# A two-layer transformer kernel: the order of the first items, and expert weights loaded in halves

### What does this kernel compute?

```python
# x (4, 256, 128), ctx (4, 512, 128), fp32; 16 heads of 64
x = x + L0_xattn(ctx, layernorm(x), ...)
x = x + L0_ffn(layernorm(x), w_gate, w_in, w_out)
x = x + L1_xattn(layernorm(x), ctx, ...)
x = x + L1_ffn(layernorm(x), ...)

def L0_xattn(ctx, lat, ...):
    c, l = layer_norm(ctx, ln_m_g, ln_m_b), layer_norm(lat, ln_l_g, ln_l_b)
    q = l @ Wq
    k, v = split(concatenate([c, l], axis=1) @ Wkv)        # 768 keys
    return softmax(q k^T / 8) v @ Wout                     # per head

def L0_ffn(x, ...):                                        # 8 experts, top 2, no activation
    for e in range(8):
        h = x @ w_in[e].T                                  # w_in (8, 512, 128)
        y = y + gates[:, e:e + 1] * (h @ w_out[e].T)       # w_out (8, 128, 512)
```

### What was edited?

In the first items, the statistics of batches 2 and 3 are taken ahead of the first maximum, and that of batch 2 ahead of the first query's low part. ACT copies the next query's high part between the two halves of items 0 to 2 and no longer behind both, and DVE's low part of it goes ahead of the high part of the next batch's keys. Batch 3's normalisation moves from ahead of item 2 to behind it. The weights of layer 0's experts are loaded as 32 transfers of 128 KB, one with each of the items 5 to 36, where they were 16 of 256 KB over the items 5 to 20.

```diff
--- before.py
+++ after.py
@@ -305,6 +305,15 @@
                     sp.dma_start_transpose(dst, phl[:, n % 2, j, :]).then_inc(probsT_landed[j][n % 2], 16)
 
             w_in_v = A["L0_ffn_w_in"].rearrange("e (t p) d -> p e t d", p=P)
+
+            def half_in(e, i):
+                t = slice(i * FT // 2, (i + 1) * FT // 2)
+                load(sp, w_in_sb[:, e, t, :], w_in_v[:, e, t, :], w_in_loaded)
+
+            def half_out(e, i):
+                f = slice(i * FF // 2, (i + 1) * FF // 2)
+                load(sp, w_out_sb[:, e, f], A["L0_ffn_w_out"][e][:, f], w_out_loaded)
+
             keys_back(0)
             for n in range(ITEMS):
                 probs_T(n)
@@ -312,10 +321,10 @@
                     keys_back((n + 1) // 2)
                 if n == B:
                     small_loads()
-                if B < n <= B + E:
-                    load(sp, w_in_sb[:, n - B - 1, :, :], w_in_v[:, n - B - 1, :, :], w_in_loaded)
-                if B + E < n <= B + 2 * E:
-                    load(sp, w_out_sb[:, n - B - E - 1, :], A["L0_ffn_w_out"][n - B - E - 1], w_out_loaded)
+                if B < n <= B + 2 * E:
+                    half_in((n - B - 1) // 2, (n - B - 1) % 2)
+                if B + 2 * E < n <= B + 4 * E:
+                    half_out((n - B - 2 * E - 1) // 2, (n - B - 2 * E - 1) % 2)
                 e = n - (ITEMS - 8)
                 if e in (0, 1):
                     load(sp, w1n[:, e, :, :], w1_v[:, e, :, :], w1_loaded[e])
@@ -377,9 +386,8 @@
             keys_rstd(0, 0, CT, 2)
             keys_rstd(1, 0, KT, 3)
             keys_rstd(2, 0, KT, 4)
+            keys_rstd(B - 1, 0, KT, B + 1)
             for n in range(ITEMS):
-                if n == 1:
-                    keys_rstd(B - 1, 0, KT, B + 1)
                 probs_low(n, 0)
                 if n < 2:
                     keys_low(n + 1, 0)
@@ -504,15 +512,14 @@
             for k in range(2):
                 normalise_keys(2, k, 4)
             for n in range(ITEMS):
-                if n == 2:
-                    for k in range(2):
-                        normalise_keys(B - 1, k, B + 1)
                 if LAG <= n < ITEMS - 1:
                     queries_high(n + 1)
                 exponentials(n, 0)
                 if n in pairs_AB:
                     pair_AB(pairs_AB[n])
                 probs_high(n, 0)
+                if n < LAG:
+                    queries_high(n + 1)
                 if n < 2:
                     keys_T(n + 1, 0)
                     keys_T(n + 1, 1)
@@ -524,10 +531,10 @@
                     attended_high(n - LAG)
                 exponentials(n, 1)
                 probs_high(n, 1)
-                if n < LAG:
-                    queries_high(n + 1)
-                    if n in pairs_T:
-                        pair_T(pairs_T[n])
+                if n == 2:
+                    pair_T(pairs_T[n])
+                    for k in range(2):
+                        normalise_keys(B - 1, k, B + 1)
 
             def w_out_T(e):
                 act.wait_ge(w_outT_made, e + 1)
@@ -815,8 +822,9 @@
             keys_high(0, 0, low=True)
             keys_high(0, 1, low=True)
             pair_AB_low(0)
+            key_stats(2)
             queries_low(0)
-            key_stats(2)
+            key_stats(B - 1)
             for n in range(ITEMS):
                 maximum(n, 0)
                 if LAG <= n < ITEMS - 1:
@@ -824,13 +832,11 @@
                 if n in pairs_AB:
                     pair_AB_low(pairs_AB[n])
                 maximum(n, 1)
+                if n < LAG:
+                    queries_low(n + 1)
                 if n < 2:
                     keys_high(n + 1, 0)
                     keys_high(n + 1, 1)
-                if n < LAG:
-                    queries_low(n + 1)
-                if n == 0:
-                    key_stats(B - 1)
                 if n in (3, 4):
                     keys_high(B - 1, n - 3)
                 if n >= LAG:
@@ -1304,8 +1310,8 @@
                               start=f == 0, stop=f == FT - 1)
                 last.then_inc(moe0_made, 1)
 
-            pe.wait_ge(w_in_loaded, 16 * E)
-            pe.wait_ge(w_out_loaded, 16 * E)
+            pe.wait_ge(w_in_loaded, 32 * E)
+            pe.wait_ge(w_out_loaded, 32 * E)
             pe.wait_ge(probs_ready, 2 * ITEMS)
             for n in range(ITEMS - 3, ITEMS):
                 for half in range(2):
```

### What did one profiled run look like?

One profiled execution on the slowest core, in us unless ns is written; L12 is line 12 of the kernel. 1 busy time (PEld: TensorE's weight loads), 2 busy tenths in 40 slices (PEclk: granted clock), 3 DMA queues, 4 the chain that ended last, 5 costly groups with the idle time before them and its releaser, 6 DMA issues.

```text
span 541.8 us, 11802 instructions
## 1 busy us (share of the span) xinstructions
PE 496.4 (92%) x4149; PEld 375.7 (69%) x4149; DVE 393.9 (73%) x1028; ACT 384.3 (71%) x748; POOL 250.1 (46%) x192
## 2 busy tenths in 40 slices
PE   5468979999999999999999999899899699999993
PEld 5236757777777777777777777795568586777763
DVE  4455746776676776776767776568978769999998
ACT  4668858899898898898998998735644644455461
POOL 4275646676677676766766776612610200000002
PEclk9669998999999999999999999998999979999998
DMA  7446899999988698897877799900000201111001
GB/s 197 104 98 136 139 209 232 195 250 231 204 175 171 152 174 135 167 183 162 156 168 164 161 212 184 206 1 0 3 1 1 78 1 40 41 41 39 1 2 39
DMA packets 225846, 65.73 MB, mean 121 GB/s; under 512 B 208656, under 2 KB 223360, under 8 KB 225792
## 3 DMA queue, kind: packets, MB, share of 16 engines
q1 hardware_dynamic: 223888, 64.37, 58.2%
q10 hardware_dynamic: 1904, 0.66, 0.5%
HBM read 12.58 MB, written 0.52 MB: 24 GB/s over the span
## 4 chain that ended last, share of the span: by engine, by line
PE 63%; DVE 10%; ACT 3%; issue 3%; DMA 2%; POOL 1%; DVEq 0%; ACTq 0%
PE ps L1214 16%; PE ps L1232 6%; PE ps L1234 6%; PE ps L1233 6%; PE ps L1142 3%; PE ps L1502 2%; PE ps L1503 2%; PE ps L1504 2%; PE ps L1487 2%; PE ps L1489 2%; PE ps L1488 2%; DMA ptT<-phl 2%; ACT probs L480 2%; PE ps L1303 1%; PE ps L1252 1%
## 5 line engine op out<-in xcount | busy, mean ns | idle before, releaser
L361 POOL TENSOR_TENSOR phl<-probs,phl 128x768 f16<-128x768 f32 x128 | 210.4, 1644 | 109.9 <-ACT phl L488 109.9
L791 DVE TENSOR_REDUCE neg_max<-ps 128x1 f32<-128x768 f32 x128 | 121.8, 952 | 47.5 <-PE ps L1214 47.3
L480 ACT ACTIVATE probs<-ps,neg_max 128x768 f32<-128x768 f32 x128 | 115.7, 904 | 11.8 <-DVE neg_max L791 7.1
L1214 PE MATMUL ps<-kv,qkh 128*128 128x512 f16 (+1 forms) x512 | 108.7, 336 | 13.6 <-ACT qkh L474 7.8
L488 ACT CAST phl<-probs 128x768 f16<-128x768 f32 x128 | 106.5, 832 | 11.3 <-DMA ptT<-phl 7.7
L1232 PE MATMUL ps<-ptT,kv 128*128 128x256 f16 x384 | 105.0, 273 | 5.3 <-issue 3.8
L1234 PE MATMUL ps<-ptT,kv 128*128 128x256 f16 x384 | 105.0, 273 | 0.0
L1233 PE MATMUL ps<-ptT,kv 128*128 128x256 f16 x384 | 105.0, 273 | 0.0
L356 POOL TENSOR_TENSOR rstd<-var_e,minus_half 128x4 f32<-128x4 f32 (+2 forms) x14 | 14.4, 1030 | 161.2 <-DVE var_e L721 148.6
L1214 PEld LDWEIGHTS ps<-kv,qkh 128*128 128x128 f16 x512 | 47.9, 100 | 36.1 <-ACT qkh L474 15.0
L1214 PE MATMUL ps<-kv,qkl 128*128 128x512 f16 (+1 forms) x256 | 64.8, 336 | 0.0
(11 more groups left out here) (185 smaller groups left out, 947.9 us busy)
## 6 DMA issues: line engine op xcount, KB each, us to landing
ptT<-phl SPq DMA_TRANSPOSE x128, 3.4
w_in_sb<-in_L_ffn_w_in SPq DMA_DIRECT2D x8, 256.0 KB, 3.5
mid<-in_L_ffn_w_out SPq DMA_DIRECT2D x8, 256.0 KB, 3.1
w1n<-in_L_ffn_w SPq DMA_DIRECT2D x8, 256.0 KB, 2.7
w2n<-in_L_ffn_w SPq DMA_DIRECT2D x8, 256.0 KB, 2.9
w<-in_L_xattn_Wkv SPq DMA_DIRECT2D x1, 896.0 KB, 6.4
ctx_sb<-in_ctx SPq DMA_DIRECT2D x3, 256.0 KB, 7.1
w<-in_L_xattn_Wq SPq DMA_DIRECT2D x1, 448.0 KB, 3.2
```

The costliest lines, as they stand in the source:

```text
L361: pool.tensor_tensor(lo, probs[:, j, :], hi, ALU.subtract).then_inc(probs_low_ready, 1)
L480: nc.scalar.activation(probs[:, j, :], S_PS[j][:, 0:NK], ACT.Exp, bias=neg_max[:, j:j + 1], accum_out=den[:, 2 * (n % 8) + j, :]).then_inc ...
L791: nc.vector.tensor_reduce(neg_max[:, j:j + 1], S_PS[j][:, 0:NK], op=ALU.max, axis=AX.X, negate=True).then_inc(max_ready, 1)
L1214: last = mm(S_PS[j][:, lo:hi], w[:, n % 2, q], keys[:, b, lo:hi], start=start, stop=w is qkl, skip_group_check=True)
```

### How fast was the old version?

| | us |
|---|---|
| time, median of 3 runs | 544.10 (543.54 to 544.72) |
| the profiled execution's own time | 543.58 |
| its span | 541.8 |
| PE busy | 496.4 (92%) |
| DVE, ACT, POOL busy | 393.9, 384.3, 250.1 |
| PE busy in 20 to 40 us, granted clock | 10.72, 0.67 |
| PE busy in 40 to 80 us, granted clock | 33.59, 0.96 |
| PE busy in 75 to 80 us | 2.10 of 5.00 |
| PE busy in 80 to 85 us, granted clock | 4.69, 0.66 |
| PE busy in 120 to 160, 160 to 200 and 200 to 240 us | 39.85, 39.85, 39.84 |

### What was predicted before the run?

PE was taken as full past 120 us, so only the start could give time: 2.8 us there plus 1.0 at the expert-load stall made 3.8, from 544.1 to 540.3 us, with 8 chances in 10 for 537.3 to 543.2.

### Did it help?

Run time went down by 2.6%.

| | before, us | after, us |
|---|---|---|
| median | 543.82 (541.77 to 544.72, 4 runs) | 529.56 (528.59 to 530.17, 4 runs) |
| ratio | | 0.9741, 95% interval 0.9710 to 0.9773 |
| span of the profiled execution | 541.8 | 528.0 |
| mean granted clock | 0.962 | 0.983 |

What follows compares the result with a forecast made beforehand.

Steps and rivals of the forecast that it cites:

- 2.8 at the start: First items: the earlier first exponential (about 2.3 us) and item 3's earlier query copy (0.5 us net) together give 2.8 us.
- 1.0 at the stall behind the first expert load: Transposes behind the first expert load: half the transfer takes 0.8 us off the stall, 0.2 us off the slow stretch.
- nothing past 120 us: Past 120 us PE is busy 39.85 of each 40 us, so later halves cost or bring nothing.
- The first exponential 2.3 us sooner: Before item 0's exponential: batch 2's statistics in DVE's idle time end ACT's normalisation about 2.3 us sooner; item 1's scores follow.
- Between items 1 and 2 the keys' low part on POOL, not the query, binds: Between items 1 and 2: POOL's low part of the keys sets the pace, so the earlier query copy brings nothing.
- Item 3: the earlier copy less the normalisation ahead of its exponentials, 0.5 us net: Item 3: query copy some 2 us sooner still; batch 3's normalisation, 2.5 us of ACT, takes most back; 0.5 us net.
- The fear that this normalisation would grow into the stall later: Batch 3's normalisation delays item 3, late keys delay transposes, the 77 us stall grows: 545.3 us; slower given 0.06.

### Why was the prediction wrong?

The prediction was 540.3 us, 3.8 below before, from three terms: 2.8 at the start, 1.0 at the stall behind the first expert load, nothing past 120 us. Measured were 529.56 us, 14.3 below. The direction was right. The main cause of the outcome is the order of the first items: with it alone and the loads as before, the kernel took 532.46 us against 543.61, 11.1 of the 14.3 us. In the changed kernel it shows as a query that PE no longer waits for: 5.79 and 3.49 us at items 1 and 2 before, 0.62 and 1.32 after.

- **The first exponential 2.3 us sooner, as batch 2's normalisation ends sooner.** Right: 22.97 to 20.53 us, 2.44, where equal code differs by 0.6 to 0.7 us between traces.
- **"Between items 1 and 2 the keys' low part on POOL, not the query, binds, so the earlier query copy brings nothing there."** This is the step that failed. Item 1 reads batch 0's keys, which were long there, and item 2's, batch 1's, were ready at 28.65 us, 8.6 us before their use. PE's scores of items 1 and 2 waited 5.79 and 3.49 us for the query itself, and the rows of PE named it. With the query copied between the halves, and the statistics and the normalisation moved as well, item 1's exponential comes 3.73 us closer to item 0's (8.67 to 4.94 us) and item 2's 3.35 closer to item 1's (8.68 to 5.33), 7.1 us that the sum had at zero. The query copy by itself brings 0.17 and 1.45 us of this, and 1.95 more up to item 3. About 1.9 of them are the clock: the six score matmuls of the first half span 1.13 us after and 2.07 before, at items 1 and 2 alike (2 x 0.94).
- **The parts taken singly.** With the query copy alone the kernel took 538.99 us (-4.6), with statistics and normalisation alone 541.58 (-2.0, within its uncertainty). Together they make 11.1. With the query early, item 1's maximum waited for DVE to finish batch 3's statistics (29.80 us instead of 26.89 with these moved away), and with that gone too, batch 3's normalisation on ACT held item 2's exponential from 32.71 us, when its maximum was there, until 35.12. PE then waited 3.91 us, ran at 1.2 GHz behind it and lost 2.41 us of the 2.91 gained, and the kernel still took 538.49. With statistics and normalisation alone PE waited 3.48 us at item 3 and lost 2.3 us behind it in the same way. So the parts are worth more together because each shortens a wait, and because shorter waits (2.02 us at the most with the whole order) left PE at 2.4 GHz. How much each of the two brings isn't separated.
- **Item 3: the earlier copy less the normalisation ahead of its exponentials, 0.5 us net.** Mis-sized and of the other sign: from item 2 to item 3 it takes 7.15 us where it took 6.79, a loss of 0.36. The normalisation did stand ahead of item 3's exponential, as the step had it: it ended at 37.78 us, the maximum at 35.62. The fear that this normalisation would grow into the stall later didn't come true.
- **The stall behind the first expert load, 1.0 us.** The mechanism was right, the size wasn't: from item 7 to item 12 the kernel takes 25.63 us where it took 28.63, 3.0 less. With the order alone it is 27.24. So the halves are worth 1.6, and 1.4 come with the earlier start. Half of the transfer lands in 2.7 us, the whole took 3.5, and PE's stall falls from 3.21 to 1.28 us, with a clock of 1.00 behind it where it was 0.66. With the halves alone on the old order the time didn't move (ratio 1.0001). That the queue is late through the small loads is borne out: with them moved from item 4 to item 40, in the kernel with the new order and whole transfers, the stall was gone (3.9 us less between items 7 and 12), and 5.5 us more were spent between items 40 and 46.
- **Nothing past 120 us.** Right for the attention: 12.16 us ahead at item 12, 12.28 at the expert layer, with loads up to item 36 or not. A further 1.5 us of the profiled difference lies in later code that no part of the change touches. It goes with two slow stretches of the clock that the trace of before has there (0.66 and 0.50 in 5 us slices) and after has in part (1.00 and 0.66). Nothing shows that the change brought this.

The sum with the sizes measured: 2.4 + 7.1 - 0.4 + 3.0 + 0.1 = 12.2 us, and 1.5 of the tail.

The Trainium skill, "Perfetto Trace Analysis", section "Identifying Performance Opportunities", says to find the gaps on the engine in question and the semaphore that each waits for, and then to make that dependency start sooner. The trace agrees that the gaps of 5.79 and 3.49 us name the query as what came last. Making it sooner was not enough to close them: with the query copy alone they were still 3.04 and 3.74 us, though the scores began 3.55 and 3.73 us sooner, and the whole order left 0.62 and 1.32.

### What carries over to other kernels?

In a start-up phase, read for each wait which operand comes last, item by item, from the row that names the releaser, and check in the code which data that item reads: a plausible other bound cost this prediction 7 us. A small result that another engine waits for belongs ahead of work that no one waits for yet, and the parts of such a reordering can't be priced one by one, since the next wait shows only once the one before it is gone, and since a long wait that is left can cost the clock behind it. In a queue that feeds a steady pipeline a block of loads cost PE time at both places tried (3.9 us at item 4, 5.5 at item 40, for eleven small ones).

### What did the runs show of the hardware?

- The issue of a load of 128 KB held the SP queue as long as that of 256 KB, 0.58 us in both traces (rows of w_in, 62.11 us after and 71.85 before). Only the landing was shorter: 2.7 against 3.5 us in the median for w_in, 2.6 against 3.1 for w_out. Splitting thus costs issue time. The Trainium skill, "Perfetto Trace Analysis", section "DMA Optimizations", says that splitting may let the whole end sooner when the DMA engines are mostly idle. They weren't here (the DMA column reads 0.82 and 1.20 in the two slices around the stall), and the gain was that of the transposes behind the loads.
- A stall of PE may cost more than its length, but the length alone didn't decide it. Behind the 3.21 us stall a 5 us slice had a clock of 0.66, behind 2.85 us (query copy alone) 0.66 as well, behind 2.18 us (order alone) 0.72, and behind 2.42 us at item 40 one had 0.50. Behind 1.28 us (after), 1.77 us (halves alone), 1.98 us (statistics and normalisation alone) and also 2.53 us (query copy with batch 3's statistics moved) it stayed at 1.00.
- DVE's tiny `minus_mean` operation (128x6), 0.17 us elsewhere, took 1.53 us in the kernel with the query copy alone. It ended at 29.61 us, when POOL's 128x768 subtraction (27.95 to 29.59) did. The Trainium skill, "Perfetto Trace Analysis", section "Optimizing Scalar/DVE Operations", says that GpSimd and DVE share an SBUF read port. This row agrees with it. So does DVE's cast of a batch's keys (128x256): in the kernel before it took 1.34 us (49.49 to 50.83) beside a POOL subtraction that ended at 50.68, and with statistics and normalisation alone 0.28 us, with POOL idle. No run isolates it.
